# Attention heads with top-32 selection: maximum of eighth values per group of tiles, six homes for ranked values, flags copied inside the branch, four GpSimd operations per shift

## The chip, the cores and the metric

One core of one Trainium2 chip. The time is device microseconds of one execution; each kernel is run several times and the median is given. Engines are named as in the profile: PE is TensorE (PEld its weight loads), DVE is VectorE, ACT is ScalarE, POOL is GpSimd, SP is SyncE, which issues DMAs.

## The reference

A deformable convolution, then two attention layers over 8 images of 3136 tokens with 64 channels, then a mixture of experts. The change lies in the attention alone. For each of 8 x 8 heads (8 channels each) and both layers:

```python
scores = jnp.einsum('bhqd,bhkd->bhqk', q, kk) * scale
vals, idx = jax.lax.top_k(scores, k)          # k = 32 of 3136
w = jax.nn.softmax(vals, axis=-1)
vg = jnp.take_along_axis(v[:, :, None, :, :], idx[..., None], axis=3)
out = jnp.einsum('bhqk,bhqkd->bhqd', w, vg)
```

So each row of scores keeps its 32 greatest values, and the rest get weight zero.

## The kernel before

`heads` runs `attend` over blocks of 8 heads; the block is unrolled, and a hardware loop runs it 8 times per layer, 16 times in all. A head has 3136 rows of scores, cut in 25 tiles of 128 rows (the last has 64), so a block has 200 tiles. Five engines work on them with instructions written out in order, tied by semaphores.

Per tile: TensorE makes the scores (L301, seven matmuls of 448 columns), ScalarE evicts them to `S` (L433, four copies, a ring of eight tiles). VectorE finds the 32nd value of each row: `part_top` (L521) takes the 8 greatest of each of 28 chunks of 112 values and puts them in `C`, ordered by rank: the 28 first values, the 28 second ones, and so on. `candidates` then works on `C` of the tile before, one step after every second `part_top`: `lower` (L540) reduces the five lower ranks (140 values) to their 8 greatest; `last` (L543) takes the maximum of the 28 eighth values; four MAX8 (L548, L553) with three replacements (L549) over the 84 upper values and those 8 give the 32 greatest, in `M8`; `doubt` (L557) writes to `VI` whether the eighth values or the eighth of the lower ones exceed the 32nd, in which case the row may have missed a value. GpSimd makes the mask of the first 2432 columns from `S` and the 32nd value (L245), ScalarE that of the other 704 (L442); for the last four tiles of a block VectorE makes GpSimd's part (L563).

Checks: the tiles of a head form six groups, of 4, 4, 4, 4, 4 and 5 tiles (`CHECKS`). Some tiles behind a group, TensorE sums its columns of `VI` over the rows (`flag`, L309); VectorE copies these sums and their maximum to `FI` (`collect`, L572 and L573) and, ten chunks later, loads the maximum into a register (L579) and branches (`check`, L580). If it is zero, the branch jumps over the body. The body holds, for each tile of the group, a load of its flag and a branch, `recount` (L593 to L600: how many values reach the 32nd), another load and branch, and `search`, which selects anew over the whole row. A flagged group is rare; the body stands in the instruction stream at every one of the 48 checks of the block. Only behind the check is the group's place in `S` free (`s_free`).

Second half: TensorE computes the transposed scores again, adds the mask (L339, L348), ScalarE takes the exponential (L463), TensorE multiplies by the values (L384). The shift under the exponential is the row maximum in three bf16 parts, made by GpSimd in `shift_parts` (L258 to L263) once per set of four tiles, seven sets a head, ahead of the mask of the set's last tile; TensorE turns the parts into rows of `Q` (L319, ScalarE L448).

Of the kernel before, what the change touches and what calls it, by code (L numbers as in the profile page):

```python
# [61 lines left out]
TOP_AT = 8  # L62
LOW_AT = TOP_AT + TIERS * CHUNKS
RANKED = TOP_AT + 8 * CHUNKS
# [45 lines left out]
def check_of(t):  # L110
    return next(k for k, tiles in enumerate(CHECKS) if t in tiles)

# [7 lines left out]
def attend(nc, m, base, n):  # L120
# [4 lines left out]
    with semaphores(nc, *names) as sems, nc.Block() as block:  # L125
# [104 lines left out]
        def _(pool):  # L230
# [8 lines left out]
            def mask(tile):  # L239
# [3 lines left out]
                if mask_freed(tile):  # L243
                    pool.wait_ge(e_mm, mask_freed(tile))
                pool.tensor_scalar(mask_at(tile)[0:rows, :].bitcast(U8), m.S[0:rows, slot(tile), 0:SPLIT],  # L245
                                   m.M8[0:rows, side(i), t, 31:32], None, ALU.is_lt).then_inc(z_pool, 1)

            def shift_parts(i, g):
# [3 lines left out]
                top = m.M8[:, side(i), 4 * g:4 * g + w, 0]  # L252
# [29 lines left out]
        def _(pe):  # L282
# [22 lines left out]
            def flag(i, k):  # L305

                at = slice(CHECKS[k][0], CHECKS[k][-1] + 1)
                pe.wait_ge(viol, NT * i + CHECKS[k][-1] + 1)
                pe.matmul(flags[:, at], m.ones[:, 0:1], m.VI[:, at], start=True, stop=True).then_inc(flag_mm, 1)  # L309

            def shifts(i, g):
# [5 lines left out]
                for j, t in enumerate(set_tiles(g)):  # L317
                    rows = tile_rows(t)
                    mm = pe.matmul(maxima[:, 128 * j:128 * j + rows], m.P[0:rows, k % 2, :, j],  # L319
                                   m.identb[0:rows, 0:rows], start=True, stop=True)  # L320
# [103 lines left out]
        def _(act):  # L424
# [11 lines left out]
            def mask(tile):  # L436
# [3 lines left out]
                if mask_freed(tile):  # L440
                    act.wait_ge(e_mm, mask_freed(tile))
                act.activation(last_mask_at(tile)[0:rows, :], m.S[0:rows, slot(tile), SPLIT:TOK], ACT.Relu,  # L442
                               bias=m.M8[0:rows, side(i), t, 31:32], scale=-1.0).then_inc(z_act, 1)
# [63 lines left out]
        def _(dve):  # L507
# [9 lines left out]
            def part_top(tile, k, checked=False):  # L517
                rows = tile_rows(tile % NT)
                if k == 0 or piece_of(k) > piece_of(k - 1):
                    dve.wait_ge(a_ev, AP * tile + piece_of(k) + 1)  # L520
                ins = dve.max(m.C[0:rows, tile % 2, TOP_AT + k:RANKED:CHUNKS],  # L521
# [6 lines left out]
            def candidates(tile):  # L528
# [3 lines left out]
                C = m.C[0:rows, tile % 2, :]  # L532
                few = C[:, 0:LOW_AT]

                def top(r):
                    return m.M8[0:rows, side(i), t, 8 * r:8 * r + 8]

                def lower():
                    dve.wait_ge(tops, tile + 1)
                    return dve.max(C[:, 0:8], C[:, LOW_AT:RANKED])  # L540
# [19 lines left out]
                def mask():  # L560
                    if mask_freed(tile):
                        dve.wait_ge(e_mm, mask_freed(tile))
                    dve.tensor_scalar(mask_at(tile)[0:rows, :], m.S[0:rows, slot(tile), 0:SPLIT],  # L563
                                      m.M8[0:rows, side(i), t, 31:32], None, ALU.is_lt, saturate=False).then_inc(z_dve, 1)
                return steps + [final, doubt] + ([] if by_pool(tile) else [mask])

            def collect(i, g):

                done = len(CHECKS) * i + g + 1
                at = slice(CHECKS[g][0], CHECKS[g][-1] + 1)  # L570
                dve.wait_ge(flag_mm, done)
                dve.tensor_copy(m.FI[32:33, at], flags[:, at]).then_inc(flag_in, 1)  # L572
                dve.tensor_reduce(m.FI[32:33, 31:32], flags[:, at], AX.X, ALU.max).then_inc(flag_in, 1)  # L573

            def check(i, g):

                checked = CHECKS[g]
                dve.wait_ge(flag_in, 2 * (len(CHECKS) * i + g + 1))
                flagged = nc.vector.value_load(m.FI[32:33, 31:32], min_val=0, max_val=128)  # L579
                with nc.vector.If(flagged > 0):  # L580
                    for t in checked:
                        n_t = nc.vector.value_load(m.FI[32:33, t:t + 1], min_val=0, max_val=128)
# [1743 lines left out]
```

## Time and profile before

| | |
|---|---|
| median of 3 runs | 27,905.07 us (27,893.52 to 27,910.26) |
| the profiled execution | 27,903.66 us, its span 27,901.9 us |
| VectorE busy | 25,206.7 us, 90% |
| TensorE busy | 24,099.2 us, 86% |
| ScalarE busy | 23,366.7 us, 84% |
| GpSimd busy | 21,435.1 us, 77% |
| mean granted TensorE clock | 0.955 |

The two attention layers fill most of the span; the stages ahead, between and behind them are not touched by the change. The groups of the page with the most busy time are the masks by GpSimd, 20,128.0 us in 3136 instructions, the MAX8 over chunks by VectorE, 19,362.3 us in 89,600, the evictions, 10,291.6 us, and the exponentials, 9777.5 us. Durations of VectorE overlap: an instruction starts before the one ahead of it has ended. For the pace of an engine the starts in its timeline are read, and for its stops the table of waits. "Issue" there is a wait for which the profile shows no other engine.

### The profile page before, as it was taken

The page shows a single profiled execution, that of the slowest core. Times are in us where ns is not written, and L with a number is a line of the kernel's source. Part 1 is how long each engine was busy: PE and PEld are TensorE (multiplying, and loading weights), DVE is VectorE, ACT ScalarE, POOL GpSimd, SP SyncE. Part 2 cuts the span into 40 slices and gives each one's busy share as a digit, 9 for nine tenths or more (in the row PEclk, how much of TensorE's full clock was granted, in tenths as well). Part 3 has the DMA queues.
Part 4 walks back from the last instruction along what each step waited for, and adds up shares of the span by engine and source line. Part 5 has one row for each costly group of instructions (what it writes and reads, how often), then busy time and mean ns, then how long its engine had stood idle before and what let it go on. Part 6 is the DMA issues. An engine that isn't in the chain of part 4 may idle for free. (4 is left out here: it accounts for less than half of the span.)

```text
span 27901.9 us, 613843 instructions
## 1 busy us (share of the span) xinstructions
PE 24099.2 (86%) x191088; PEld 10911.1 (39%) x191089; DVE 25206.7 (90%) x142022; ACT 23366.7 (84%) x31097; POOL 21435.1 (77%) x8698
## 2 busy tenths in 40 slices
PE   6879898989889898888759889898889898989858
PEld 4634343434334343333334334343334343434322
DVE  7979999999999999999779999999999999999975
ACT  2269999989899899999639899999999999989923
POOL 0059898989889898888519889898889898979800
PEclk8989999999999999999969999999999999999979
DMA  1010000000000000000110000000000000000020
GB/s 54 16 71 7 7 7 6 7 7 6 6 7 7 6 7 7 6 7 7 34 59 7 6 7 6 7 7 7 6 7 7 7 7 6 7 7 6 7 71 36
DMA packets 125925, 385.98 MB, mean 14 GB/s; under 512 B 25012, under 2 KB 83396, under 8 KB 110088
## 3 DMA queue, kind: packets, MB, share of 16 engines
q1 hardware_dynamic: 119016, 323.80, 3.5%
q8 instruction: 1545, 25.31, 0.4%
q14 instruction: 2932, 24.02, 0.3%
q10 hardware_dynamic: 2432, 12.85, 0.1%
HBM read 207.58 MB, written 129.00 MB: 12 GB/s over the span
## 5 line engine op out<-in xcount | busy, mean ns | idle before, releaser
L245 POOL TENSOR_SCALAR Z<-S,M 128x2432 uint8<-128x2432 f32 (+1 forms) x3136 | 20128.0, 6426 | 2038.0 <-PE banks L348 1666.0
L521 DVE MAX8 C<-S 128x8 f32<-128x112 f32 x89600 | 19362.3, 284 | 1134.2 <-issue 557.4
L433 ACT COPY S<-banks 128x896 f32<-128x896 f32 (+1 forms) x12800 | 10291.6, 820 | 689.4 <-issue 479.0
L463 ACT ACTIVATE W<-banks 128x1024 f32<-128x1024 f32 (+1 forms) x9524 | 9777.5, 1027 | 665.2 <-PE banks L348 579.8
L339 PE MATMUL banks<-Q,K 99*128 99x512 bf16 (+2 forms) x22550 | 6210.1, 359 | 1379.3 <-ACT W L463 724.4
L301 PE MATMUL banks<-K,Q 96*128 96x448 bf16 x22400 | 6357.9, 360 | 952.3 <-ACT W L463 417.6
L384 PE MATMUL banks<-W,V 128*32 128x512 f32 (+1 forms) x45100 | 6438.5, 550 | 113.0 <-ACT W L466 78.1
L348 PEld LDWEIGHTS banks<-NEG,Z 128*128 128x128 fp8e4 x61142 | 4118.6, 98 | 1864.6 <-issue 46.3
L348 PE MATMUL banks<-NEG,Z 128*128 128x128 bf16 (+1 forms) x61142 | 4764.4, 218 | 0.0
L339 PEld LDWEIGHTS banks<-Q,K 99*128 99x128 bf16 (+1 forms) x22550 | 1610.1, 98 | 5906.0 <-ACT S L433 2460.3
L442 ACT ACTIVATE ZA<-S,M 128x704 bf16<-128x704 f32 (+1 forms) x3200 | 2880.7, 900 | 177.3 <-DVE M L553 177.3
L301 PEld LDWEIGHTS banks<-K,Q 96*128 96x128 bf16 x22400 | 1571.0, 98 | 3523.7 <-ACT S L433 1973.6
L548 DVE MAX8 M<-C 128x8 f32<-128x92 f32 x9600 | 2469.3, 257 | 1.7
L549 DVE MATCH_REPLACE8 C<-M,C 128x92 f32<-128x92 f32 x9600 | 2458.7, 256 | 0.6 <-issue 0.6
L384 PEld LDWEIGHTS banks<-W,V 128*32 128x32 f32 x45100 | 1107.3, 108 | 1851.5 <-issue 1535.2
L348 PE MATMUL banks<-NEG,ZA 128*128 128x128 bf16 (+2 forms) x19308 | 1655.9, 220 | 0.0
L348 PEld LDWEIGHTS banks<-NEG,ZA 128*128 128x128 bf16 (+1 forms) x19308 | 1371.5, 101 | 465.6 <-issue 31.5
L394 PE MATMUL banks<-O,c_fold 128*9 128x512 f32 (+1 forms) x1804 | 842.4, 549 | 203.5 <-ACT O L474 201.7
L540 DVE MAX8 C<-C 128x8 f32<-128x140 f32 (+1 forms) x3200 | 972.0, 304 | 1.6
L919 POOL MEMSET dc_tap<- 128x5600 f32 x14 | 66.7, 4767 | 1146.6 <-PE banks L942 1002.9
L557 DVE TENSOR_SCALAR VI<-C,M 128x1 f32<-128x1 f32 (+1 forms) x3200 | 870.5, 272 | 0.6
L549 DVE MATCH_VALUE_LOAD C<-M,C 128x8 f32 x9600 | 866.7, 90 | 1.6
(225 smaller groups left out, 14968.2 us busy)
## 6 DMA issues: line engine op xcount, KB each, us to landing
K<-k_parts SPq DMA_DIRECT2D x130, 147.0 KB
Q<-q_parts SPq DMA_DIRECT2D x130, 147.0 KB
q_parts<-pj_parts SPq DMA_DIRECT2D x24, 784.0 KB, 4.8
k_parts<-pj_parts SPq DMA_DIRECT2D x24, 784.0 KB, 8.7
V<-v_rows SPq DMA_DIRECT2D x130, 112.5 KB, 7.5
v_rows<-pj_vt SPq DMA_DIRECT2D x8, 1800.0 KB, 15.1
att<-OS SPq DMA_DIRECT2D x772, 18.0 KB
K<-k_parts SPq DMA_DIRECT2D x130, 98.0 KB
```

The costliest lines, as they stand in the source:

```text
L245: pool.tensor_scalar(mask_at(tile)[0:rows, :].bitcast(U8), m.S[0:rows, slot(tile), 0:SPLIT], m.M8[0:rows, side(i), t, 31:32], None, ALU.is ...
L301: mm = pe.matmul(bank[pair(score_at[a]) + j][0:rows, 0:CW], m.Q[0:ZERO_TO, side(i), 128 * t:128 * t + rows], m.K[0:ZERO_TO, side(i), at:at ...
L339: pe.matmul(bank[b + x // per][0:rows, at:at + w], m.K[0:MAX_AT + 3, side(i), 128 * k:128 * k + rows], m.Q[0:MAX_AT + 3, side(i), QW * g:Q ...
L348: mm = pe.matmul(bank[b + x // per][0:rows, at:at + cols], mask_of(NT * i + t, k, rows), m.NEG[:, 0:cols], start=False, stop=(j == len(set ...
L384: mm = pe.matmul(psO[32 * (k % 4):32 * (k % 4) + 32, 0:w], m.V1[0:rows, side(i), k, :], m.W[0:rows, at, x // per, w * (x % per):w * (x % p ...
L433: act.copy(m.S[0:rows, slot(tile), at:at + CW * w].rearrange("p (a n) -> p a n", a=w), m.AB[0:rows, pair(score_at[a]):pair(score_at[a]) + ...
L442: act.activation(last_mask_at(tile)[0:rows, :], m.S[0:rows, slot(tile), SPLIT:TOK], ACT.Relu, bias=m.M8[0:rows, side(i), t, 31:32], scale= ...
L463: ins = act.activation(m.W[:, e % 4, 0:n_banks, :], m.AB[:, b:b + n_banks, :], ACT.Exp)
L521: ins = dve.max(m.C[0:rows, tile % 2, TOP_AT + k:RANKED:CHUNKS], m.S[0:rows, slot(tile), CHUNK * k:CHUNK * k + CHUNK])
L540: return dve.max(C[:, 0:8], C[:, LOW_AT:RANKED])
L548: steps.append(lambda r=r: chained(lambda: dve.max(top(r), few)))
L549: steps.append(lambda r=r: chained(lambda: dve.match_replace(few, top(r), few, LOW)))
```

## The change

- The maximum of the eighth values is taken once for a group of tiles, over all their eighths, at the group's last tile, instead of once a tile; the `doubt` operations of the group follow it there, and the semaphore `viol` counts groups instead of tiles. The group of five takes two maxima, one for the four whole tiles and one for the tile of 64 rows.
- For this `C` has six homes instead of two. Which home and which column of `M8`, `VI` and `C8` a tile has is given by `home` and `place`; every second group runs downward. The eight lower values are written over the first eight of the lower ranks, and `few` has 91 values instead of 92.
- `collect` only reduces. The copy of the flags stands inside the branch, with a drain on either side.
- `recount` counts in four quarters, so that `J` has 784 bytes instead of 3136, and adds up the four counts.
- `shift_parts` uses four operations instead of six, with the sign moved to rows of `K`.
- The steps of `candidates` are popped after every second `part_top`, and earlier where more are left than slots.

```diff
-TOP_AT = 8
-LOW_AT = TOP_AT + TIERS * CHUNKS
-RANKED = TOP_AT + 8 * CHUNKS
+RANKED = 8 * CHUNKS
+FEW = TIERS * CHUNKS
+HOMES = 6
...
+def home(i, t):
+    first = CHECKS[check_of(t)][0]
+    if i % 2 == 0:
+        return t - first if upward(i, check_of(t)) else 4 - (t - first)
+    return 1 + t - first if upward(i, check_of(t)) else 5 - (t - first)
+
+
+def place(i, t):
+    tiles = CHECKS[check_of(t)]
+    return t if upward(i, check_of(t)) else tiles[0] + tiles[-1] - t
...
-                chained(lambda: pool.tensor_scalar(R[:, 0, :], top, -1.0, None, ALU.mult))
-                for a in range(2):
-                    chained(lambda a=a: pool.tensor_copy(P[:, a, :], R[:, a, :]))
-                    chained(lambda a=a: pool.tensor_tensor(R[:, 1 - a, :], R[:, a, :], P[:, a, :], ALU.subtract))
+                chained(lambda: pool.tensor_copy(P[:, 0, :], top))
+                chained(lambda: pool.tensor_tensor(R[:, 0, :], top, P[:, 0, :], ALU.subtract))
+                chained(lambda: pool.tensor_copy(P[:, 1, :], R[:, 0, :]))
                 pool.wait_ge(part, parts[0])
-                pool.tensor_copy(P[:, 2, :], R[:, 0, :]).then_inc(maxp, 1)
+                pool.tensor_tensor(P[:, 2, :], R[:, 0, :], P[:, 1, :], ALU.subtract).then_inc(maxp, 1)
...
-                pe.wait_ge(viol, NT * i + CHECKS[k][-1] + 1)
+                pe.wait_ge(viol, len(CHECKS) * i + k + 1)
...
-                def last():
-                    return dve.tensor_reduce(m.C8[0:rows, t:t + 1], C[:, RANKED - CHUNKS:RANKED], AX.X, ALU.max)
-
-                steps = [lambda: chained(lower), lambda: chained(last)]
+                    count[0] += 1
+                    dve.max(C[:, FEW:FEW + 8], C[:, FEW:RANKED]).then_inc(step, 1)
+
+                steps = [lower]
...
-                def doubt():
-                    dve.wait_ge(found, tile + 1)
-                    dve.tensor_scalar(m.VI[0:rows, t:t + 1], m.C8[0:rows, t:t + 1], C[:, 7:8],
-                                      m.M8[0:rows, side(i), t, 31:32], ALU.max, ALU.is_gt).then_inc(viol, 1)
...
-                return steps + [final, doubt] + ([] if by_pool(tile) else [mask])
+                last = check_of(t)
+                doubts = []
+                if t == CHECKS[last][-1]:
+                    whole = [x for x in CHECKS[last] if tile_rows(x) == 128]
+                    doubts = doubt(i, whole[0], whole[-1], t == whole[-1])
+                    if t != whole[-1]:
+                        doubts += doubt(i, t, t, True)
+                return steps + [final] + doubts + ([] if by_pool(tile) else [mask])
+
+            def doubt(i, first, end, whole_check):
...
+                def unseen(t):
+                    at = slice(place(i, t), place(i, t) + 1)
+                    if t == first:
+                        dve.wait_ge(found, NT * i + end + 1)
+                        dve.wait_ge(step, count[0])
+                    ins = dve.tensor_scalar(m.VI[0:rows, at], m.C8[0:rows, at], m.C[0:rows, home(i, t), FEW + 7:FEW + 8],
+                                            m.M8[0:rows, side(i), at, 31:32].rearrange("p a b -> p (a b)"), ALU.max, ALU.is_gt)
+                    if t == end and whole_check:
+                        ins.then_inc(viol, 1)
+
+                return [lambda: chained(lambda: dve.tensor_reduce(m.C8[0:rows, lows:highs + 1], eighth, AX.X, ALU.max))] \
+                    + [lambda t=t: unseen(t) for t in range(first, end + 1)]
...
-                dve.tensor_copy(m.FI[32:33, at], flags[:, at]).then_inc(flag_in, 1)
                 dve.tensor_reduce(m.FI[32:33, 31:32], flags[:, at], AX.X, ALU.max).then_inc(flag_in, 1)
...
                 with nc.vector.If(flagged > 0):
+                    at = checked_columns(g)
+                    dve.drain()
+                    dve.tensor_copy(m.FI[32:33, at], flags[:, at])
+                    dve.drain()
                     for t in checked:
...
-                dve.tensor_scalar(m.J[0:rows, :], m.S[0:rows, slot(NT * i + t), :], m.M8[0:rows, side(i), t, 31:32], None,
-                                  ALU.is_ge, ALU.add, accum_out=m.N[0:rows, 0:1])
+                for p in range(4):
+                    dve.tensor_scalar(m.J[0:rows, :], m.S[0:rows, slot(NT * i + t), TOK // 4 * p:TOK // 4 * (p + 1)],
+                                      m.M8[0:rows, side(i), place(i, t), 31:32], None, ALU.is_ge, ALU.add, accum_out=m.N[0:rows, 1 + p:2 + p])
+                    dve.drain()
+                dve.tensor_reduce(m.N[0:rows, 0:1], m.N[0:rows, 1:5], AX.X, ALU.add)
                 dve.drain()
...
-                    if k % 2 == 1 and steps:
+                    if steps and (k % 2 == 1 or len(steps) > (CHUNKS - k) // 2):
                         steps.pop(0)()
...
-            ("C", [128, 2, RANKED], F32), ("C8", [128, NT], F32), ("M8", [128, 2, NT, 32], F32),
...
+            ("C", [128, HOMES, RANKED], F32), ("C8", [128, NT], F32), ("M8", [128, 2, NT, 32], F32),
...
-                dve.memset(m.K[MAX_AT:MAX_AT + 3, :, :], 1.0)
+                dve.memset(m.K[MAX_AT:MAX_AT + 3, :, :], -1.0)
```

## Rows read from the trace of the kernel before

**Rows 1.** Stretch: us, busy us of PE, PEld, DVE, ACT, POOL, clock, DMA share, GB/s:

```profile
3500.00:4500.00 1000.00, 920.39 (x7604) 408.18 (x7597) 956.12 (x5782) 959.91 (x1260) 935.75 (x383) 1.00 0.02 6
```

**Rows 2.** Waits over the span: engine, line, releaser: us, times, longest:

```profile
POOL Z L245 <- PE banks L348: 1666.0, 745, 39.2
...
DVE C L521 <- issue: 557.4, 259, 4.8
DVE C L521 <- ACT S L433: 545.8, 469, 11.8
...
DVE J L593 <- issue: 134.3, 71, 3.5
```

**Rows 3.** Timeline of VectorE, an ordinary tile: start us, us, engine, line, operation:

```profile
5003.12 0.44 DVE L521 MAX8 C<-S 128x8 f32<-128x112 f32 x2
5003.48 0.16 DVE L543 TENSOR_REDUCE C<-C 128x1 f32<-128x28 f32 x1
5003.56 0.45 DVE L521 MAX8 C<-S 128x8 f32<-128x112 f32 x2
```

**Rows 4.** Timeline of VectorE at a check whose branch leaves no gap:

```profile
3837.32 0.15 DVE L572 CAST FI<-banks 1x4 int32<-1x4 f32 x1
3837.40 0.14 DVE L573 TENSOR_REDUCE FI<-banks 1x1 int32<-1x4 f32 x1
...
3839.20 1.93 DVE L521 MAX8 C<-S 128x8 f32<-128x112 f32 x10
```

**Rows 5.** Timeline of VectorE at a check whose branch leaves a gap:

```profile
3479.62 1.16 DVE L521 MAX8 C<-S 128x8 f32<-128x112 f32 x6 [2.20 <-issue]
```

**Rows 6.** Busy time in four heads in sequence, 25 tiles each:

```profile
17636.01:17813.93 177.92, 164.20 (x1368) 72.89 (x1367) 170.75 (x1039) 171.73 (x227) 168.49 (x68) 1.00 0.02 7
17813.93:17993.18 179.25, 165.37 (x1379) 73.47 (x1377) 170.99 (x1037) 172.97 (x228) 168.62 (x69) 1.00 0.02 7
17993.18:18174.69 181.51, 167.56 (x1398) 74.48 (x1398) 170.44 (x1038) 175.24 (x230) 169.26 (x70) 1.00 0.02 7
18174.69:18351.58 176.89, 163.18 (x1362) 72.46 (x1355) 170.62 (x1038) 170.69 (x225) 167.97 (x68) 1.00 0.02 7
```

**Rows 7.** Busy time in the third of these heads, in another pass:

```profile
23913.87:24095.56 181.69, 167.74 (x1398) 74.49 (x1398) 170.46 (x1037) 175.41 (x231) 169.43 (x70) 1.00 0.02 7
```

**Rows 8.** The page's DMA queues: packets, MB, share of 16 engines:

```profile
q8 instruction: 1545, 25.31, 0.4%
q14 instruction: 2932, 24.02, 0.3%
```

**Rows 9.** The page's busy times of the engines, with their instructions:

```profile
PE 24099.2 (86%) x191088; PEld 10911.1 (39%) x191089; DVE 25206.7 (90%) x142022; ACT 23366.7 (84%) x31097; POOL 21435.1 (77%) x8698
```

**Rows 10.** Groups of VectorE's instructions by shape: busy us, mean ns:

```profile
L548 DVE MAX8 M<-C 128x8 f32<-128x92 f32 x9216 | 2371.5, 257 | 0.0
...
L540 DVE MAX8 C<-C 128x8 f32<-128x140 f32 x3072 | 933.3, 304 | 0.0
```

**Rows 11.** The flag matmul's line: what it waited for, us and times:

```profile
  DVE VI L557: 23.6, 43
```

**Rows 12.** Timeline of VectorE at a flagged check with a recount:

```profile
5666.37 3.48 DVE L593 TENSOR_SCALAR_CACHE_REDUCE J<-S,M 128x3136 uint8<-128x3136 f32 x1 [0.32 <-issue]
5669.77 0.08 DVE L593 DVE_READ_ACCUMULATOR J<-S,M 128x1 f32 x1
5669.93 0.84 DVE L597 STREAM_TRANSPOSE NT<-N 32x32 f32<-32x32 f32 x4
```

**Rows 13.** Timeline of GpSimd from the first of six shift operations to the next mask:

```profile
5023.80 0.23 POOL L258 TENSOR_SCALAR R<-M 128x4 f32<-128x4 f32 x1
...
5025.31 6.44 POOL L245 TENSOR_SCALAR Z<-S,M 128x2432 uint8<-128x2432 f32 x1
```

**Rows 14.** VectorE's waits in the third head of rows 6:

```profile
DVE C L521 <- issue: 6.2, 3, 2.2
DVE C L521 <- ACT S L433: 5.6, 5, 2.5
```

More of the change, by code:

```diff
@@ L111, in check_of, with upward, set_place, checked_columns @@
     return next(k for k, tiles in enumerate(CHECKS) if t in tiles)
+def upward(i, g):
+    return (i + g) % 2 == 0
+def home(i, t):
[6 more added lines that the diff above has]
+    return t if upward(i, check_of(t)) else tiles[0] + tiles[-1] - t
+def set_place(i, g):
+    return min(place(i, t) for t in set_tiles(g))
+def checked_columns(k):
+    return slice(CHECKS[k][0], CHECKS[k][-1] + 1)
 def piece_of(k):
@@ L245, in mask @@
                 pool.tensor_scalar(mask_at(tile)[0:rows, :].bitcast(U8), m.S[0:rows, slot(tile), 0:SPLIT],
-                                   m.M8[0:rows, side(i), t, 31:32], None, ALU.is_lt).then_inc(z_pool, 1)
+                                   m.M8[0:rows, side(i), place(i, t), 31:32], None, ALU.is_lt).then_inc(z_pool, 1)
             def shift_parts(i, g):
@@ L318, in shifts @@
                     rows = tile_rows(t)
-                    mm = pe.matmul(maxima[:, 128 * j:128 * j + rows], m.P[0:rows, k % 2, :, j],
+                    mm = pe.matmul(maxima[:, 128 * j:128 * j + rows], m.P[0:rows, k % 2, :, place(i, t) - set_place(i, g)],
                                    m.identb[0:rows, 0:rows], start=True, stop=True)
@@ L442, in mask @@
                 act.activation(last_mask_at(tile)[0:rows, :], m.S[0:rows, slot(tile), SPLIT:TOK], ACT.Relu,
-                               bias=m.M8[0:rows, side(i), t, 31:32], scale=-1.0).then_inc(z_act, 1)
+                               bias=m.M8[0:rows, side(i), place(i, t), 31:32], scale=-1.0).then_inc(z_act, 1)
             def shift_rows(i, g):
@@ L517, in part_top @@
             def part_top(tile, k, checked=False):
-                rows = tile_rows(tile % NT)
+                i, t = divmod(tile, NT)
+                rows = tile_rows(t)
                 if k == 0 or piece_of(k) > piece_of(k - 1):
                     dve.wait_ge(a_ev, AP * tile + piece_of(k) + 1)
-                ins = dve.max(m.C[0:rows, tile % 2, TOP_AT + k:RANKED:CHUNKS],
+                ins = dve.max(m.C[0:rows, home(i, t), k:RANKED:CHUNKS],
                               m.S[0:rows, slot(tile), CHUNK * k:CHUNK * k + CHUNK])
@@ L531, in candidates @@
                 rows = tile_rows(t)
-                C = m.C[0:rows, tile % 2, :]
-                few = C[:, 0:LOW_AT]
+                C = m.C[0:rows, home(i, t), :]
+                few = C[:, 0:FEW + 7]
                 def top(r):
-                    return m.M8[0:rows, side(i), t, 8 * r:8 * r + 8]
+                    return m.M8[0:rows, side(i), place(i, t), 8 * r:8 * r + 8]
                 def lower():
                     dve.wait_ge(tops, tile + 1)
-                    return dve.max(C[:, 0:8], C[:, LOW_AT:RANKED])
-                def last():
-                    return dve.tensor_reduce(m.C8[0:rows, t:t + 1], C[:, RANKED - CHUNKS:RANKED], AX.X, ALU.max)
-                steps = [lambda: chained(lower), lambda: chained(last)]
+                    count[0] += 1
+                    dve.max(C[:, FEW:FEW + 8], C[:, FEW:RANKED]).then_inc(step, 1)
+                steps = [lower]
                 for r in range(4):
@@ L553, in final, with mask @@
                     dve.max(top(3), few).then_inc(found, 1)
[L555 removed]
+                def mask():
                     dve.wait_ge(found, tile + 1)
[L557 to L560 removed]
                     if mask_freed(tile):
@@ L563, in mask @@
                     dve.tensor_scalar(mask_at(tile)[0:rows, :], m.S[0:rows, slot(tile), 0:SPLIT],
-                                      m.M8[0:rows, side(i), t, 31:32], None, ALU.is_lt, saturate=False).then_inc(z_dve, 1)
-                return steps + [final, doubt] + ([] if by_pool(tile) else [mask])
+                                      m.M8[0:rows, side(i), place(i, t), 31:32], None, ALU.is_lt, saturate=False).then_inc(z_dve, 1)
+                last = check_of(t)
+                doubts = []
@@ new lines, in candidates @@
+                if t == CHECKS[last][-1]:
[5 more added lines that the diff above has]
+            def doubt(i, first, end, whole_check):
+                rows = tile_rows(end)
+                low, high = sorted((home(i, first), home(i, end)))
+                lows, highs = sorted((place(i, first), place(i, end)))
+                eighth = m.C[0:rows, low:high + 1, RANKED - CHUNKS:RANKED]
+                def unseen(t):
[9 more added lines that the diff above has]
+                    + [lambda t=t: unseen(t) for t in range(first, end + 1)]
@@ L604, in search @@
                 S = m.S[0:rows, slot(NT * i + t), :]
-                M8 = m.M8[0:rows, side(i), t, :]
+                M8 = m.M8[0:rows, side(i), place(i, t), :]
                 dve.drain()
```

12 lines of the change are left out of this document (6 added, 6 removed).

## Prediction

> **What bounds the kernel now.** I read the stretches first: in 1000 us from the middle of the attention stage VectorE is busy 956, ScalarE 960, GpSimd 936 and TensorE 920 [rows 1]. Four engines are near their limit, so busy shares don't name the bound; waits do. The table of waits [rows 2] shows that GpSimd's one large wait is for TensorE to free a mask buffer (1666 us in 745 waits), and no row of the table has an engine waiting for GpSimd: it isn't the bound. VectorE waits 557 us for "issue", which is no other engine, and 546 us for ScalarE's evictions. So VectorE's own sequence sets the pace, in some places ScalarE. The timeline of an ordinary tile [rows 3] shows VectorE's instructions closer to each other than their durations, because neighbours overlap. What an instruction costs is therefore the distance between starts: the maximum over 28 eighths takes 180 ns by duration but moves the next start by 0.08 us only; two MAX8 of 112 values move it by 0.36 us.
>
> The "issue" wait is the row to stop at. At most checks the MAX8 after the branch follow without a gap [rows 4]; at others, with the same work ahead of them, VectorE stands still for 2.20 us [rows 5]. Both branches jump over the same kind of body (recount and search of the checked tiles). There are 48 checks in the unrolled block of 8 heads, which runs 16 times, 768 checks. Looked through one by one, 17 of the 48 places show the gap (2.0 to 2.7 us from start to start) in every pass in which they jump, and the other places in none. 259 waits of 557 us together make 2.15 us each [rows 2]. A place in the code, not the data, decides: a head with many such places takes 181.51 us in one pass and 181.69 in another, the head behind it 176.89 in the first [rows 6, 7].
>
> Which places are these? Instructions arrive as packets: q8 brings 25.31 MB in 1545 packets, q14 24.02 MB in 2932 [rows 8], so 16.4 and 8.2 KB each. q8 is TensorE's by its size: 25.31 MB over its 382,177 matmuls and weight loads [rows 9] is 66 bytes each, or 64 with the sequencer's own. A packet of 8.2 KB is then 128 instructions. In the compiled list of the kernel before, a checked tile has 42 instructions inside the branch (value load and branch 4, recount 11, value load and branch 4, search 23), so the jump passes 1 + 4 x 42 = 169, and 209 in the group of five (its 64-row tile has two transposes fewer). I numbered the list, cut it in blocks of 128 from an unknown first offset, and asked at which checks the target lies two or more blocks past the branch. With any of 14 neighbouring offsets this picks the 17 places and no others (one more check has a gap that is VectorE's own 2.4 us mask). So a jump into the next block is free, and a jump past it waits 2.2 us for a fetch.
>
> The Trainium skill ("Runtime: NRT & Kernel Launch", Instruction fetch mechanics) states such a rule: a taken branch whose target is outside the window of two blocks stalls for a fetch, with blocks of 16 KiB, 256 instructions. The trace agrees on the mechanism; by its block size no jump of 169 or 216 could leave the window and there would be no such gap, so for this queue the 8.2 KB packets of the row decide.
>
> **The change part by part.** Sums are against the profiled execution, 27,903.7 us, 1.4 below the median of the three runs; I ignore that.
>
> Maximum of the eighths: 25 per head at 0.08 us become 7: six over 4 x 28 = 112 values, one over 28. The 112-value MAX8 moves the next start by 0.18 [rows 3]; I take that for the six. 2.00 - 6 x 0.18 - 0.08 = 0.84 us a head, 108 us in 128 heads. Flags: the copy leaves the straight path; the reduce starts 0.08 us after it [rows 4]; 768 x 0.08 = 61 us. Candidates: 91 instead of 92 in seven operations; 140 against 92 values is 304 against 257 ns [rows 10], 1 ns per value, 175 ns a head, 22 us. Together 190 us of VectorE's path. Where VectorE waits for ScalarE a part is hidden: I take 150, between 100 and 190. The six homes and reversed places move addresses, no count: 0.
>
> The doubts of a group now stand at its last tile, 13 steps (15 for the group of five) in place of 10, so its flag is ready some 6 to 8 MAX8 later, about 2 us. TensorE already waits 43 times, 23.6 us in all, for that value [rows 11]; behind its flag matmul are queued the scores, for which ScalarE and then VectorE wait. Bounds: 0, if TensorE had slack, to 2 us in each of 128 heads, 256. Only the group of five has short slack (0.05 us in the worst heads, 3 in the middle; the others 3 or more), and a VectorE that is later elsewhere leaves scores in store: I take 0, and keep the rest as a rival.
>
> Inside the branch: 71 flagged checks (the "issue" waits ahead of L593) [rows 2] get a drain, the copy and a drain: between 0.08 and 0.5 us each, the copy alone or with both drains exposed; 0.4 gives 28. Recounts (75 and one of 64 rows): one pass of 3136 values takes 3.40 us to its accumulator read and 0.16 more to the next start, 3.56 [rows 12]. A quarter is 0.85 us if all of that goes by the value, 1.10 if a value takes 1 ns [rows 10] and the rest is fixed. Four with 0.16 each make 4.04 to 5.04, and the sum and its drain 0.25: +0.7 to +1.7 us, the middle 1.2, 76 x 1.2 = 91. Together 119 (62 to 167), all on VectorE's path.
>
> GpSimd: four operations at about 0.25 us from start to start in place of six [rows 13], 0.5 us in each of 896 sets, 450 us off GpSimd. It waits for TensorE for more than that and nothing waits for it: 0. The "-1" rows and the reversed columns of the shift cost nothing anywhere.
>
> **The jump is the term that matters.** A recount in quarters adds three times (operation, accumulator read, drain), a reduce and a drain: 11 instructions, 53 per tile. With the copy and its drains a jump passes 1 + 3 + 4 x 53 = 216, and 267 in the group of five. A jump of 169 leaves the next block from 41 of 128 places in a block, one of 216 from 88, one of 267 from all. Counted on: between two checks VectorE executes 166 instructions instead of 173 (three reduces, a copy and four separate waits fewer, one wait more), so checks lie 382 apart, heads 2385, the first check 12 earlier. With the 14 offsets 33 to 36 of the 48 jumps leave the next block, six in each of five heads and one to three in the others; if I am wrong by some instructions the count moves between 33 and 39. I take 34, so 17 more, x 16 = 272, less the 9% that are flagged and run through the body: 247 more gaps.
>
> Their price: at 2.15 us each, 531 us. Some is hidden, because a VectorE that stops lets the evictions get ahead. Four heads in sequence hold 1, 2, 4 and 1 such jumps and take 177.92, 179.25, 181.51 and 176.89 us with the same busy time of VectorE [rows 6]; in the third the table of waits has three of 2.2 us as "issue" and hides the fourth in a 2.5 us wait for ScalarE [rows 14]. From 177.4 to 181.5 for three jumps is 1.37 us each. 247 x 1.37 = 338. Sum: 27,904 + 338 - 150 + 119 = 28,211, say **28,210**.
>
> **Rivals.** (1) The added jumps are paid in full: heads with six of them leave nothing to hide. 531 - 190 + 119 = +460: 28,364. For it: 2.20 us stands bare [rows 5]; against it: the slope of the four heads [rows 6]. (2) The longer jumps cost nothing more, as under a window large enough for both lengths, or if another condition than distance picks the 17 places. Then only the steps count: -190 to -100 and +62 to +167, 27,776 to 27,971; with all of the 190 and the middle of the other 27,833, **faster**. It decides if the number of gaps stays near 259. The block size in the Trainium skill would give this result. Against it: the fit over 48 places. (3) The late flag makes TensorE wait about 1 us or more in most heads: +130 to 256 on the forecast, 28,340 to 28,466. For it: the 43 waits [rows 11]; against it: the store of scores. (4) GpSimd is the hidden bound in heads with few jumps, and its 450 us come back in part: 28,050. Against it: nobody waits for it.
>
> **How the numbers follow.** Forecast (jumps partly hidden, from 28,030, 233 jumps at 1.1 us, -190 and +62, to 28,320, 247 at 1.6, -150 and +167) 0.55; rival 1 0.2; rival 2 0.1; rival 3 0.07; rival 4 0.05; anything else 0.03. The range 27,980 to 28,440 leaves out rival 2 and the far ends of 1 and 3. A measurement of this kernel can tell about 0.2%, 56 us. Rival 2 falls half into faster, half into no change, with some of rival 4 beside it: faster 0.08, same 0.08, slower 0.84.
>
> **What would show it.** The changed profile should have about 500 "issue" waits ahead of the MAX8 where there were 259, some 1050 us; waits for ScalarE's evictions down from 546 us; heads with six gaps near 183 us and heads with one near 176; tiles away from checks at the old distance or 0.01 us under it; checks without a gap shorter by 0.08; about 900 maxima of eighths in place of 3200; four operations of GpSimd per set. If the "issue" waits stay near 259, the jump length is not the cause and the forecast falls; if they double and the time is nearly unchanged, they were hidden by ScalarE.

## The result and the profile after

The changed kernel takes 28,214.1 us (median of 4 runs, 28,206.8 to 28,237.4) against 27,901.8 us before (27,893.5 to 27,910.3): 1.0113 times as long, interval 1.0096 to 1.0131, +312 us. The forecast was 28,210. The number fits; its three terms don't, so that it fits is luck. Where no check is flagged, the jumps (+338) and the saved steps (-150) come to +6 us together; with the flagged checks, put at +119, comes all the rest.

The profiled execution has a span of 28,235.7 us. Its page, the busy times (as in [rows 9]) and the two instruction queues (as in [rows 8]):

```profile
PE 24158.8 (86%) x191088; PEld 10939.3 (39%) x191089; DVE 25167.4 (89%) x139660; ACT 23402.3 (83%) x31097; POOL 21028.5 (74%) x6906
...
q8 instruction: 1545, 25.31, 0.4%
q14 instruction: 3145, 25.76, 0.3%
```

VectorE and GpSimd have fewer instructions and less busy time than before, and the kernel is slower. The table of waits over the span (engine, line, releaser: us, times, longest us), as in [rows 2]:

```profile
POOL Z L269 <- PE banks L371: 2434.5, 746, 42.4
...
DVE C L545 <- ACT S L456: 714.1, 594, 11.6
DVE C L545 <- issue: 636.4, 370, 4.5
DVE J L641 <- issue: 207.5, 83, 5.2
```

There are more "issue" waits ahead of the MAX8, 370 where there were 259, but 1.7 us each (2.15 before), and waits for ScalarE rose where the forecast had them fall. The row on J is the waits ahead of recounts, in flagged checks: 207 us against 134. What the flag matmul's line waited for, as in [rows 11]:

```profile
  DVE VI L603: 138.5, 71
```

The flag comes late oftener than it did. The groups of instructions by line show the recounts (four instructions each) and the searches (one each):

```profile
L641 DVE TENSOR_SCALAR_CACHE_REDUCE J<-S,M 128x784 uint8<-128x784 f32 (+1 forms) x324 | 333.4, 1029 | 230.6 <-issue 207.5
...
L667 DVE SCALAR_TENSOR_TENSOR Z<-S,Z 128x2432 fp8e4<-128x2432 f32 (+1 forms) x8 | 21.5, 2691 | 1.0 <-issue 0.4
```

So 81 recounts and 8 searches. The same line before (L617) has 5 searches, and there were 76 recounts. The data are the same.

A check that leaves a gap, on VectorE's timeline (start us, us, engine, line, operation, idle time and what ended it), beside [rows 5]:

```profile
4780.33 0.15 DVE L616 TENSOR_REDUCE FI<-banks 1x1 int32<-1x4 f32 x1
4780.52 0.46 DVE L545 MAX8 C<-S 128x8 f32<-128x112 f32 x2
4780.89 0.24 DVE L575 MAX8 M<-C 128x8 f32<-128x91 f32 x1
4781.04 1.50 DVE L545 MAX8 C<-S 128x8 f32<-128x112 f32 x8
4784.09 0.64 DVE L545 MAX8 C<-S 128x8 f32<-128x112 f32 x3 [1.55 <-issue]
```

Eight MAX8 run between the last candidates' step and the gap; in the timeline of [rows 5] there are four, behind the doubt. In both traces the first instruction after the jump starts, at most of these checks, 2.8 to 2.9 us after the branch's own record. After the change six or seven MAX8 are mostly still in VectorE's queue at the branch and run meanwhile (fewer at the group of five); before, mostly one or two, probably since the doubt's wait at a late chunk held the queue back. The time from branch to next instruction is as long as it was, and more of it lies beside work.

The four heads of [rows 6] and the fifth behind them, in the changed kernel (stretch, length, busy us and instructions of PE, PEld, DVE, ACT, POOL, clock, DMA share, GB/s):

```profile
17895.09:18074.31 179.22, 165.39 (x1378) 73.40 (x1376) 168.61 (x1015) 173.08 (x228) 165.48 (x54) 1.00 0.02 7
18074.31:18253.34 179.03, 165.04 (x1374) 73.18 (x1372) 168.76 (x1014) 172.84 (x228) 165.47 (x54) 1.00 0.02 7
18253.34:18432.75 179.41, 165.47 (x1381) 73.52 (x1378) 168.59 (x1013) 173.25 (x228) 165.48 (x54) 1.00 0.02 7
18432.75:18612.04 179.29, 165.34 (x1378) 73.41 (x1376) 168.79 (x1015) 173.14 (x228) 165.49 (x54) 1.00 0.02 7
18612.04:18799.16 187.12, 169.00 (x1387) 74.86 (x1384) 174.58 (x1028) 174.32 (x229) 165.49 (x54) 0.98 0.02 6
```

The first four have six gaps each and take 179.0 to 179.4 us, not 183. Before, with 1, 2, 4 and 1 gaps, they took 176.9 to 181.5. The fifth holds one flagged check and takes 7.9 us more than the mean of the four.

### The profile page after: what moved, and what is told of

It is laid out like the page before. It is cut to its first block and busy times, and to the rows that moved or that the text cites. A ratio compares the mean times of both kernels' runs of the same rounds, so it can differ in the third digit from the quotient of the medians.

```text
span 28235.7 us, 608089 instructions
## 1 busy us (share of the span) xinstructions
PE 24158.8 (86%) x191088; PEld 10939.3 (39%) x191089; DVE 25167.4 (89%) x139660; ACT 23402.3 (83%) x31097; POOL 21028.5 (74%) x6906
## 5 line engine op out<-in xcount | busy, mean ns | idle before, releaser
L545 DVE MAX8 C<-S 128x8 f32<-128x112 f32 x89600 | 19624.9, 299 | 1381.9 <-ACT S L456 714.1
L571 DVE MATCH_REPLACE8 C<-M,C 128x91 f32<-128x91 f32 x9600 | 2628.7, 274 | 0.0
L570 DVE MAX8 M<-C 128x8 f32<-128x91 f32 x9600 | 2610.6, 272 | 1.7
L571 DVE MATCH_VALUE_LOAD C<-M,C 128x8 f32 x9600 | 1044.0, 109 | 1.6
L603 DVE TENSOR_SCALAR VI<-C,M 128x1 f32<-128x1 f32 (+1 forms) x3200 | 940.1, 295 | 5.2
```

The source lines that it names most:

```text
L545: ins = dve.max(m.C[0:rows, home(i, t), k:RANKED:CHUNKS], m.S[0:rows, slot(tile), CHUNK * k:CHUNK * k + CHUNK])
L570: steps.append(lambda r=r: chained(lambda: dve.max(top(r), few)))
L571: steps.append(lambda r=r: chained(lambda: dve.match_replace(few, top(r), few, LOW)))
```

## The experiments

The first question was whether the jumps make the time (the forecast's mechanism), or something else that happens to sum up to the same. Ratios are to the kernel before as timed beside them: 27,920.4 us (median of 7) for the first four kernels, 27,905.2 (7) for the next four, 27,910.5 (10) for the last three.

**Longer jumps alone.** The kernel before with 12 more drains at the end of each search, so that a jump passes 217 instructions (269 in the group of five) and the straight path is as it was.

```diff
-                dve.drain()
+                for _ in range(13):
+                    dve.drain()
```

> The kernel before with twelve more drains at the end of each tile's search, which runs five times in all: a check's jump passes 217 instructions instead of 169 (269 instead of 209 in the group of five), and nothing that runs at an unflagged check changes. If the length of the jump makes the gaps, 41 to 48 of the 48 places in the block have one instead of 17, the table of waits shows some 650 to 700 gaps (those with an eviction that came last among the waits for ScalarE), each of about 2.2 us, and the time is 28,500 to 28,850 us. If the places of the gaps have another cause, it stays at 27,900 within 0.3%.

Measured: 28,090.5 us, 1.0061 (1.0044 to 1.0078), +170. The mechanism holds: 33 of the 48 places now have a gap (17 and one mask before), 544 distances over 1.2 us behind a branch instead of 334. Both numbers of the expectation were too high, 41 to 48 places and 28,500 us or more. The price falls: 170 us for 210 added gaps is 0.81 us each, where the forecast had 1.37 and its first rival 2.15.

**Shorter jumps.** The changed kernel without the second load, branch and search: jumps of 108 and 132.

```diff
                             recount(i, t)
-                            most = nc.vector.value_load(m.NI[0:1, 0:1], min_val=0, max_val=TOK)
-                            with nc.vector.If(most > TOPK):
-                                masks_made(dve, NT * i + t)
-                                search(i, t)
```

> The changed kernel without the second load and branch and the search behind them, so rows that need the search keep their first selection: the jump passes 108 instructions (132 in the group of five). If the gaps come from the length of the jump, nearly all of the 37 places lose theirs. The eight searches are worth about 220 us by themselves, the gaps up to 1050 us, of which waits for ScalarE give part back: 26,950 to 27,400 us. If the gaps don't matter to the time, only the searches go: 27,950 to 28,000.

Measured: 27,779.1 us, 0.9950 (0.9933 to 0.9966), between the two expectations. The gaps are gone (106.5 us in 65 waits are left), the waits for ScalarE took their place:

```profile
DVE C L545 <- ACT S L456: 947.0, 1503, 10.7
...
DVE C L545 <- issue: 106.5, 65, 3.7
```

The five heads of before, as stretches of this kernel:

```profile
17523.33:17702.49 179.16, 165.46 (x1379) 73.47 (x1377) 169.81 (x1013) 172.96 (x228) 165.45 (x54) 1.00 0.02 6
17702.49:17881.74 179.25, 165.38 (x1380) 73.48 (x1377) 169.85 (x1014) 172.97 (x228) 165.45 (x54) 1.00 0.02 6
...
18240.15:18423.98 183.83, 167.44 (x1383) 74.82 (x1380) 174.40 (x1028) 173.70 (x228) 165.46 (x54) 0.98 0.02 6
```

A head without any gap takes 179.2 us too. What was gained against the changed kernel lies in heads with a flagged check: the fifth is 183.8 us instead of 187.1. A floor at 179.2 that VectorE's gaps don't set: that was new, and the next kernels ask what it is.

**Checks in halves.** The changed kernel with each group's check split in two, so that a jump passes half the body.

```diff
-COLLECT_AT = [14] * 5 + [18]
-CHECK_AT = [24] * 5 + [26]
+COLLECT_AT = [10] * 5 + [18]
+CHECK_AT = [(13, 25)] * 5 + [(19, 26)]
...
-                checked = CHECKS[g]
+                checked = CHECKS[g][2 * part:] if part == 1 else CHECKS[g][0:2]
```

> The changed kernel with each check cut in two, for the first two tiles of the group and for the rest, some twelve chunks apart (the flags are reduced four chunks earlier for that): each jump passes 110 instructions (161 for the last three tiles of the group of five), and everything is computed. If a jump into the next block of 128 is free, one or two of 96 places keep a gap; the second load and branch cost VectorE little. Gaps worth 650 to 1050 us go: 27,200 to 27,600 us, faster than both kernels. If a branch costs a fetch whatever its length, there are twice as many gaps and the time rises above 28,400.

Measured: 28,210.8 us, 1.0102 (1.0085 to 1.0119): the time of the changed kernel, and neither expectation. "Issue" waits are many and short, 734.0 us in 932: from start to start VectorE now loses about 0.6 us at each first half, and 2.5 us remain in the group of five. A flagged group also enters both halves. Heads without a flag take 178.9 us in the mean, so this run says again that gaps under the floor cost nothing.

**92 candidates.** The changed kernel with one value more in `few`, as before the change.

```diff
-                few = C[:, 0:FEW + 7]
+                few = C[:, 0:FEW + 8]
```

> The changed kernel with 92 instead of 91 candidates in the four rounds, as before, all else as changed. If the 91 candidates make the additional flagged checks, recounts and searches (75, 81 and 8 in place of 71, 76 and 5), these come back to 71, 76 and 5, worth three searches of some 28 us and a few recounts of 9 to 10 us: 28,070 to 28,120 us. If they come from elsewhere, the time stays at 28,214 plus some 20 us for the longer operations.

Measured: 28,130.1 us, 1.0075 (1.0058 to 1.0092): 84 us of the 312 come from the 91 candidates. This kernel has 79 recounts (316 instructions) and 5 searches, so the searches are those of before and three recounts are still too many:

```profile
L641 DVE TENSOR_SCALAR_CACHE_REDUCE J<-S,M 128x784 uint8<-128x784 f32 (+1 forms) x316 | 325.1, 1029 | 224.7 <-issue 202.2
...
L667 DVE SCALAR_TENSOR_TENSOR Z<-S,Z 128x2432 fp8e4<-128x2432 f32 x5 | 13.5, 2692 | 0.8 <-issue 0.5
```

The eighth of the lower values was the 92nd candidate. By the kernel's text, where it belongs to the 32 largest, a tile without it counts too many and is searched: three searches and two recounts more, and a search holds VectorE for some 30 us (stops with a search 36 to 46 us, with one recount alone 9.75 in the mean before and 11.93 after).

**The changed body in the old order.** The kernel before with the recount in quarters and the flags copied inside the branch; every step outside stays where it was. Jumps of 216 and 267, as in the changed kernel.

```diff
+                    at = slice(CHECKS[g][0], CHECKS[g][-1] + 1)
+                    dve.drain()
+                    dve.tensor_copy(m.FI[32:33, at], flags[:, at])
+                    dve.drain()
...
+                for p in range(4):
+                    dve.tensor_scalar(m.J[0:rows, :], m.S[0:rows, slot(NT * i + t), TOK // 4 * p:TOK // 4 * (p + 1)],
+                                      m.M8[0:rows, side(i), t, 31:32], None, ALU.is_ge, ALU.add, accum_out=m.N[0:rows, 1 + p:2 + p])
+                    dve.drain()
+                dve.tensor_reduce(m.N[0:rows, 0:1], m.N[0:rows, 1:5], AX.X, ALU.add)
```

> The kernel before with the changed body alone: recount in quarters, the flags copied inside the branch between two drains; all else as before. Jumps pass 216 and 267 instructions, so the gaps are those of the padded kernel e1 (28,091 us), and the difference to it is the price of the longer body in 71 flagged checks: about 119 us (1.7 us a check) by the recorded sum, 28,200; about 200 us (near 3 us a check) by the comparison of flagged heads in the traces, 28,290. If the body's price is nothing, 28,090.

Measured: 28,672.9 us, 1.0277 (1.0259 to 1.0294), +768, far outside what was expected. Its table of waits over the span:

```profile
DVE C L521 <- issue: 1334.1, 607, 4.8
DVE C L521 <- ACT S L433: 447.3, 146, 13.4
```

All that VectorE waited for in one head, and then that head among the stretches:

```profile
DVE C L521 <- issue: 14.1, 7, 2.5
```

```profile
18499.55:18683.78 184.23, 166.17 (x1384) 73.65 (x1382) 169.72 (x1033) 173.68 (x228) 168.90 (x69) 1.00 0.02 7
```

In the old order VectorE stands still for 2.2 us at a jump, 44 of the 48 places have it, and in this head VectorE waits for nothing else: here it is the bound. The "issue" waits grow by 777 us and the time by 768, but these are not the same microseconds, since the time also has the longer body in it. Heads show the price: 57 of them hold a flagged check neither before nor after the change (counted from a head's first MAX8 to the next head's, the first and last head of a block left out). They take 183.5 us in the mean where the kernel before takes 178.5, with 6 gaps instead of 2.4, so 1.4 us for an added gap. Over 128 heads that is some 640 us, an estimate; the rest is near the longer body's price, as a stop with one recount is 2.3 us longer than before and there are 71 flagged checks. The changed kernel, with the same branch lengths and the steps in another order, is 456 us faster.

**No check is ever flagged**, in the kernel before and in the changed one. Neither recounts nor searches, and rows in doubt keep their first selection:

```diff
-                with nc.vector.If(flagged > 0):
+                with nc.vector.If(flagged > 100):
```

> The kernel before with a branch condition that is never met (flag above 100): no recount and no search runs, flagged rows keep their first selection, the instructions that stand there are the same. Flagged heads are about 9 us longer each in the trace, some 620 us in all: 27,280 us. If ScalarE fills the time that a flagged check takes, less than 300 us goes.

> The changed kernel with a branch condition that is never met (flag above 100), so no recount, no search, no copy. If the flagged checks make most of the 312 us of the change, this one is within 60 us of the kernel before without them: 27,270 to 27,330 us. If the jumps make it, as the recorded sum has it (338 less 150), it stays 150 to 250 us above that one.

Measured: 27,336.3 us (27,334 to 27,345; 0.9797, 0.9781 to 0.9813) and 27,342.4 us (27,340 to 27,350; 0.9800, 0.9784 to 0.9817). With all jumps taken, the two differ by 6 us:

```profile
DVE C L521 <- ACT S L433: 699.4, 713, 11.1
DVE C L521 <- issue: 449.2, 213, 2.5
```

in the kernel before, and in the changed one

```profile
DVE C L545 <- ACT S L456: 820.8, 791, 11.0
DVE C L545 <- issue: 551.8, 353, 2.3
```

Jumps and steps together are worth +6 us here, not +188. Flagged checks cost 27,901.8 - 27,336.3 = 566 us before and 28,214.1 - 27,342.4 = 872 after: +306. Whatever the jumps cost only behind a flagged check is in this second figure.

**No branch at all**, in the changed kernel (the load of the flag stays, and rows in doubt keep their first selection):

```diff
                 flagged = nc.vector.value_load(m.FI[32:33, 31:32], min_val=0, max_val=128)
-                with nc.vector.If(flagged > 0):
-                    ...
```

> The changed kernel without the branch and its body (the flag is still reduced and loaded), so flagged rows keep their first selection: no jump, no gap, none of the 49 jumps' fetches. If ScalarE sets the pace of the heads and the gaps lie under its work, the time is that of the changed kernel whose branch is never taken, within 80 us. If the gaps are paid as the recorded sum has it, it is 500 to 900 us below that.

Measured: 27,292.2 us, 0.9780 (0.9764 to 0.9797). All gaps of the changed kernel together, 594 distances over 1.2 us in the kernel above (353 of them "issue" in its table, others under waits for ScalarE), are worth 50 us where nothing is flagged. The largest of VectorE's waits over the span:

```profile
DVE C L545 <- ACT S L456: 1218.6, 2001, 7.9
```

One head among the stretches, and then all that ScalarE waited for in it:

```profile
17392.23:17571.49 179.26, 165.38 (x1380) 73.48 (x1377) 169.80 (x1014) 172.98 (x228) 165.46 (x54) 1.00 0.02 6
```

```profile
ACT W L486 <- PE banks L371: 3.9, 7, 0.9
ACT S L456 <- PE banks L324: 1.0, 2, 0.5
```

ScalarE waits 4.9 us in a head of 179.3 and VectorE waits for it: ScalarE sets the floor. VectorE's slack under it is 1218.6 / 128 = 9.5 us a head. Six gaps of 1.6 us are 9.6: they just fit. Six of 2.2 us are 13.2 and don't: 3.7 us over the slack, which comes near the 183.5 us of the old order if its slack is like this one.

**A lower floor.** If ScalarE is the floor, moving a block of 128 mask columns from ScalarE to GpSimd must move it.

```diff
-FAR = 19
+FAR = 20
```

> The changed kernel without branch and body, as e8 (27,292 us; flagged rows keep their first selection), and with the border between GpSimd's and ScalarE's part of the mask moved from column 2432 to 2560: ScalarE's operation on 704 columns (0.90 us) gets some 0.12 us shorter, 25 times a head, GpSimd's (6.42 us) some 0.34 us longer. If ScalarE sets the pace of a head without gaps (179.2 us), heads fall to about 176 and the time to 26,880 to 26,980 us. If VectorE or TensorE sets it, the time stays at 27,290.

> The changed kernel with the border of the mask at column 2560, all else as changed. A head with six gaps holds some 178.4 us of VectorE's work and gaps, just under ScalarE's 179.2; with ScalarE at 176 VectorE becomes the bound there. So only 0.5 to 1 us a head can go, more in the two heads of eight without gaps: 28,050 to 28,150 us. If the gaps cost nothing at all, the whole 390 us goes: 27,820.

Measured without the branch: 27,098.8 us, 0.9710 (0.9694 to 0.9727), 193 us less than with the old border, about half of what was expected. A head:

```profile
17262.53:17440.19 177.66, 165.23 (x1380) 73.57 (x1378) 169.66 (x1014) 170.46 (x228) 173.43 (x55) 1.00 0.02 6
```

ScalarE's busy time falls by 2.5 us, the head by 1.6, and GpSimd's rises from 165.5 to 173.4: its waits in the head shrink from 12.2 to 2.6 us, so it is the next bound. With the branch: 28,102.9 us, 1.0070 (1.0054 to 1.0087), 111 less than the changed kernel, as expected. The floor exists, and ScalarE's work sets most of it.

**Together.** The changed kernel with 92 candidates, `FAR = 20`, and checks in halves, each with a reduce of its own flags, so that a flagged tile enters one half only.

```diff
-                few = C[:, 0:FEW + 7]
+                few = C[:, 0:FEW + 8]
...
+                for part in range(2):
+                    dve.tensor_reduce(m.FI[32:33, 30 + part:31 + part], flags[:, part_columns(i, g, part)], AX.X, ALU.max).then_inc(flag_in, 1)
```

> All that the runs point to, on the changed kernel, with everything computed: 92 candidates (84 us, e4), the border of the mask at 2560, and checks in two halves, each with its own flag, so that jumps pass 110 instructions (161 at most) and a flagged half runs through half the body. ScalarE's pace falls by some 390 us and the flagged checks by 100 to 250: 27,400 to 27,700 us, below both kernels. If the halves bring gaps of their own or the flagged checks stay as long, 27,750 to 27,900.

Measured: 27,820.0 us (7 runs, 27,813 to 27,830), 0.9969 (0.9957 to 0.9980): 90 us under the kernel before and 394 under the changed one. The first expectation, 27,400 to 27,700, missed; the second, with gaps of the halves' own, holds: 647.0 us of "issue" waits in 892 stops are left.

## Why the prediction was right in its number and not in its steps

**That longer jumps leave the next block more often** held. The changed kernel has a gap at 37 of 48 places, in reach of the 33 to 39 that were allowed, above the 34 that were taken. Longer jumps alone make 33, and nearly the same lengths with the changed body in the old order 44: where the code lies decides too.

**The price of a gap failed.** "From 177.4 to 181.5 for three jumps is 1.37 us each" took the slope of [rows 6] for the price. That slope is neither the bare gap nor what it does to the time. The bare gap depends on how much is queued behind the branch: 2.2 us before, about 1.6 after, because the changed order leaves six or seven MAX8 there. And the time saw 0.81 us of each added one in the old order with the pad, 1.4 with the changed body, where VectorE is the bound (near 1.37 by chance), and 50 us for all of them together in the changed kernel with nothing flagged, because there they fit under ScalarE. Four heads are also too few: in the kernel before with nothing flagged, 32 heads with one gap take 178.7 us in the mean and 64 with three 179.5, so 0.4 us a gap. The heads of [rows 6] swing around ScalarE's 179.2 us, some ahead and some behind, probably by what evictions had been stored; the slope has this in it. The term is not +338 in the changed kernel: its gaps cost 50 us there, and something more in heads behind a flagged check (below).

**The saved steps were as large as said and gave nothing.** The maxima of eighths take 144 us from start to start instead of 258: 114 less, forecast 108. But "where VectorE waits for ScalarE a part is hidden: I take 150" should have been nearly all of it. With nothing flagged the two kernels differ by 6 us. Tiles away from checks, forecast at the old distance, lie 6.39 us apart instead of 6.69, and the last tile of a group, which now holds its doubts, is longer (7.3 us): inside a head that ScalarE paces, saved steps only move the waiting. "VectorE's own sequence sets the pace, in some places ScalarE" was the wrong way round for heads with few gaps; in [rows 6], busy times of 171 to 175 us for ScalarE against 171 for VectorE pointed that way.

**The flagged checks were sized at 119 us and measured 306.** 84 of it is the 91st candidate becoming the last: the forecast costed it as a shorter operand and overlooked that it changes which tiles are flagged and searched. "The six homes and reversed places move addresses, no count: 0" missed as well. With 92 candidates there are still 74 flagged checks where there were 71, and the three more are all of the tile of 64 rows. Its recounts are four in the changed kernel, of four instructions each (the same 16 with 92 candidates), and one before:

```profile
L641 DVE TENSOR_SCALAR_CACHE_REDUCE J<-S,M 64x784 uint8<-64x784 f32 x16 | 16.3, 1021 | 18.1 <-issue 17.0
L593 DVE TENSOR_SCALAR_CACHE_REDUCE J<-S,M 64x3136 uint8<-64x3136 f32 x1 | 3.5, 3471 | 1.7 <-issue 1.7
```

The kernel's text gives a reason, which no run isolates. With reversed places this tile gets a column of `VI` that a tile of 128 rows had a head earlier, and `flag` sums all 128 rows, so the old flags of the lower 64 count again. Each of the three stands one head behind a recount in the same group. Their heads are 8.6, 10.6 and 12.3 us longer than in the kernel before, 31 us together.

Part of the rest is the body itself. A stop with one recount, from the last MAX8 ahead of it to the first behind it, takes 9.75 us in the mean of 62 before and 11.93 in 64 after. Of the 2.2 us more, 1.1 lie ahead of the recount (the copy and the wait for it ahead of the value load) and 1.2 between the first recount instruction and the transposes, the quarters and their sum; behind these 0.1 is saved. The forecast had 0.4 and 1.2: the recount was sized right (though the upper bound of a quarter is 1.05 us by its own figures, not 1.10), and the copy was undersized. One of them, the same check as in [rows 12]:

```profile
5682.31 1.50 DVE L545 MAX8 C<-S 128x8 f32<-128x112 f32 x8
5683.89 0.15 DVE L626 CAST FI<-banks 1x4 int32<-1x4 f32 x1
5684.91 1.03 DVE L641 TENSOR_SCALAR_CACHE_REDUCE J<-S,M 128x784 uint8<-128x784 f32 x1 [0.86 <-issue]
...
5687.55 1.03 DVE L641 TENSOR_SCALAR_CACHE_REDUCE J<-S,M 128x784 uint8<-128x784 f32 x1 [0.47 <-issue]
...
5690.03 0.84 DVE L647 STREAM_TRANSPOSE NT<-N 32x32 f32<-32x32 f32 x4
```

From the first recount instruction to the transposes it is 5.12 us where it was 3.56 (4.76 in the mean), and 0.86 us stand idle between copy and recount. Without the three, 64 flagged checks have no search and make 141 us at 2.2 each.

The remaining 50 or so were not isolated. The likely reason is that less of a stop is made up, since VectorE has little slack left beside its gaps. Of the 57 heads without a flag, 19 stand straight behind one with a flag. They take 177.1 us in the mean before the change where the other 38 take 179.2, so 2.1 us are won back. In the changed kernel it is 178.9 and 179.3, with longer jumps alone 179.4 and 179.5. So the jumps do cost something behind a flagged check, which kernels with nothing flagged can't show. The granted clock of TensorE may have a part in it: over the 41 heads with a flag before (the last heads of blocks left out) its mean is 0.970 before and 0.961 after, with 0.998 where nothing is flagged, the loss being stretches at the lower level, 1.2 GHz. What that costs was not separated. The fifth head without the search body, 183.8 us against 187.1, fits the lost slack, but that kernel also has a shorter body. Whether an unsplit recount in the changed kernel would give this back was not tried, since its scratch row has no room there.

**GpSimd at zero** held (an engine does wait for it in one small row, TensorE 16 us in 16 waits for the shift, which the forecast passed over): 1792 instructions fewer (8698 to 6906), its busy time per head 165.5 us instead of 168.5, and its wait for TensorE grew by more than it saved. **The late flag at zero** held for the time: the flag matmul waited 138.5 us instead of 23.6, in 71 of 768 cases instead of 43, and neither heads without a flag nor the kernel with nothing flagged show it.

**The rivals.** Full price for the jumps was wrong here, and in the old order too (1.4 us of 2.2). No price for the jumps came closest to the truth in the changed kernel (50 us with nothing flagged), but its time, 27,833, was missed because it took the flagged checks from the same wrong term and the saved steps as gained. Of the signs named ahead, the waits for ScalarE that rose instead of falling and the heads of 179 instead of 183 us spoke against the forecast's working although its sum fitted: with nothing flagged +50 or less for the jumps and almost nothing for the steps, and +306 for the flagged checks with what the jumps cost behind them.

## What to carry to other kernels

A stop on one engine costs what is left of it after the slack to the next engine: measure that slack (here 9.5 us a head, from a kernel without the stops) before a gap or a saved instruction is priced, and don't read the price from heads that differ in several things. Cutting a candidate list by one value is a change of the data path: count how often the rare path is taken, since here three more searches and two more recounts cost 84 us. A place that tiles of different height use in turn has to be cleared or summed by the rows in use, or old flags count again. A total that fits proves no term; leaving the rare path out in both kernels separated the terms in two runs, up to what the two paths cost each other.

## What was not expected of the hardware

At most jumps with a gap, the time from the taken branch to the next VectorE instruction was the same 2.8 to 2.9 us in both kernels, so the visible gap is this minus what is queued: 2.2 us before, mostly with one or two MAX8 queued, about 1.6 after, mostly with six or seven. Here that made 0.6 us a jump. The records of q14 show a packet of 8192 bytes behind each unflagged branch: it starts about 1.0 us behind the branch where there is a gap and 1.15 us where there is none. So a block is loaded behind both kinds of jump, and VectorE stands still only at the first. The Trainium skill ("Runtime: NRT & Kernel Launch", Instruction fetch mechanics) states that a taken branch to a target outside the fetched window stalls for a fetch; the trace agrees, with 33 places when only the jump was lengthened, and with none of the regular gaps at jumps of 108. Two stops also show inside a longer body: 0.86 us behind the copy and 0.47 us between two quarters of a recount, put down to "issue" both times.
